# A three-layer graph kernel: code order at the ends of passes, and where the first columns of the edge pass are copied

## The diff under test

Three things are changed. TensorE's late code at the end of a pass is written twice: first for ordered targets, then for unordered ones, each under its own test. VectorE and TensorE load the flag, and VectorE also the number of sweeps, before the end-of-pass sweep and not after it, and the unordered chunks of VectorE become a loop. The target table is staged in four buffers instead of two; VectorE's columns of groups 0 to 3 of the edge pass are copied in 12 pieces of 16 columns, one after every second chunk of the target table, and ScalarE copies its columns of all four groups before the own terms.

```diff
--- before.py
+++ after.py
@@ -35,6 +35,7 @@
 EDGE_AHEAD = 4
 FULL_SLOT = SLOTS - 1
 OUT_BUFS = 3
+B_BUFS = 4
 COL_AHEAD = 3
 HALF = SLOTS // 2
 BY_DVE = 56
@@ -156,7 +158,7 @@
         due, lead, least, none_far = (hot_flat[0:1, at:at + n] for at, n in (
             (1024, (ROUNDS + 2) * SLOTS), (1280, G), (1536, 1), (1544, 1)))
         a_rows = onehot_t[:, :, :].rearrange("p k (c f) -> p k c f", f=H)[:, :, 0:CB, :]
-        b_rows = hidden[:, :, 0:CB, :]
+        b_rows = hidden[:, :, :, :].rearrange("p k (h c) f -> p (k h) c f", c=CB)
         u_cols = acc[D:2 * D, :]
         u_bytes = u_cols.bitcast(U8)
         U_BASE = nc.lookup_mloc(acc).addr + D * PARTITION_STRIDE
@@ -244,7 +246,7 @@
         a_stored_early = sem("a_stored_early")
         a_stored = {when: [sem(f"a_stored_{when}_{k}") for k in range(2)] for when in ("unordered", "last")}
         stats_step = sem("stats_step")
-        b_stored = [sem(f"b_stored_{k}") for k in range(2)]
+        b_stored = [sem(f"b_stored_{k}") for k in range(B_BUFS)]
         window_loaded = [sem(f"window_loaded_{k}") for k in range(2)]
         onehot_t_ready, expanded, messages_added, hidden_ready = (sem(n) for n in (
             "onehot_t_ready", "expanded", "messages_added", "hidden_ready"))
@@ -258,7 +260,7 @@
 
         def stored_chunks(sems, chunks):
 
-            return [(sems[k], 16 * len([c for c in chunks if c % 2 == k])) for k in range(2)]
+            return [(sems[k], 16 * len([c for c in chunks if c % len(sems) == k])) for k in range(len(sems))]
 
         def wait_first_rows(eng):
 
@@ -309,13 +311,26 @@
             eng.wait_ge(sweep_tab_ready, 1)
             return eng.value_load(ordered[0:1, 0:1], min_val=0, max_val=1)
 
-        def late_chunks(eng, body, chunks=CHUNKS):
-
-            with eng.If(is_ordered(eng) < 1):
-                for c in range(AHEAD):
-                    body(c, c % 2)
+        def late_either(eng, flag, body):
+
+            with eng.If(flag > 0):
+                body(range(AHEAD, CHUNKS), "last")
+            with eng.If(flag < 1):
+                body(range(AHEAD), "unordered")
+                body(range(AHEAD, CHUNKS), "last")
+
+        def late_chunks(eng, body, chunks=CHUNKS, flag=None):
+
+            with eng.If((is_ordered(eng) if flag is None else flag) < 1):
+                early_pairs(eng, body)
             for c in range(AHEAD, chunks):
                 body(c, c % 2)
+
+        def early_pairs(eng, body):
+
+            with eng.Fori(0, AHEAD, 2) as i:
+                for k in range(2):
+                    body(i + k, k)
 
         def for_chunks(eng, body):
 
@@ -324,12 +339,13 @@
                     body(i + k, k)
             body(CHUNKS - 1, 0)
 
-        def sweep(eng, body):
-
-
-
+        def count_sweeps(eng):
             eng.wait_ge(sweep_tab_ready, 1)
-            many = eng.value_load(sweep_tab[0:1, G - 1, 1:2], min_val=0, max_val=G * FAR)
+            return eng.value_load(sweep_tab[0:1, G - 1, 1:2], min_val=0, max_val=G * FAR)
+
+        def sweep(eng, body, many=None):
+
+            many = count_sweeps(eng) if many is None else many
             with eng.If(many > 0):
                 with eng.Fori(0, G) as g:
                     first = eng.value_load(sweep_tab[0:1, bass.ds(g, 1), 0:1].rearrange("p a b -> p (a b)"),
@@ -487,12 +503,11 @@
             for_groups(sp, fetch_rows("conv1"), {SLOTS - 1: lambda c, g: store_table(c, 0)})
             late_chunks(sp, store_table)
 
-            def store_chunk(table, rows, copied, stored):
-                def body(c, k):
-                    sp.wait_ge(copied, c + 3)
-                    sp.dma_start(table[bass.ds(c * CN, CN), :].rearrange("(b p) f -> p b f", p=P),
-                                 rows[:, k]).then_inc(stored[k], 16)
-                for_chunks(sp, body)
+            def store_targets():
+                for c in range(CHUNKS):
+                    sp.wait_ge(b_copied, c + 3)
+                    sp.dma_start(b_tab[c * CN:(c + 1) * CN, :].rearrange("(b p) f -> p b f", p=P),
+                                 b_rows[:, c % B_BUFS]).then_inc(b_stored[c % B_BUFS], 16)
             def store_source(c, k, stored):
                 sp.wait_ge(a_copied, c + 3)
                 sp.dma_start(a_tab[bass.ds(c * CN, CN), :].rearrange("(b p) f -> p b f", p=P),
@@ -842,6 +857,7 @@
             def sweep_sums(p, rows, messages=None):
 
                 s = sw[p]
+                many, flag = count_sweeps(dve), is_ordered(dve)
                 dve.wait_ge(added[p], G + 2)
                 dve.sem_inc(s["added"], 1)
 
@@ -859,8 +875,9 @@
                     window = sums(p)[0:rows, bass.ds(far_base(dve, g, j) * U, W)]
                     dve.tensor_tensor(window, ps_a[0:rows, 0, 0:W], window, ALU.add).then_inc(s["added"], 1)
                     dve.wait_ge(s["added"], n + 2)
-                sweep(dve, body)
+                sweep(dve, body, many)
                 dve.sem_inc(pass_done, 1)
+                return flag
 
             def take_column(out, col):
                 return dve.tensor_reduce(out.unsqueeze(2), col.unsqueeze(2), AX_X, ALU.max)
@@ -906,8 +923,8 @@
             dve.wait_ge(weights_loaded, 16 * 9)
             dve.wait_ge(table_stored["conv1"], 16 * STORES["conv1"])
             dve.sem_inc(scaled["conv1"], 2)
-            conv_sums("conv1", {3: lambda c, g: second_table(c, 0)})
-            late_chunks(dve, second_table)
+            flag = conv_sums("conv1", {3: lambda c, g: second_table(c, 0)})
+            late_chunks(dve, second_table, flag=flag)
 
             STEPS = 4
 
@@ -951,9 +968,9 @@
 
             dve.wait_ge(table_stored["conv2"], 16 * CHUNKS)
             dve.sem_inc(scaled["conv2"], 2)
-            conv_sums("conv2", {2: lambda c, g: finish_variance(update_x(c, 0), c, 1),
-                                3: lambda c, g: finish_shift(c, 1)})
-            late_lists(dve, update_list)
+            flag = conv_sums("conv2", {2: lambda c, g: finish_variance(update_x(c, 0), c, 1),
+                                       3: lambda c, g: finish_shift(c, 1)})
+            late_lists(dve, update_list, flag)
 
             dve.tensor_tensor(wself_sb[:, :], wab_sb[:, 0, :], wab_sb[:, 1, :], ALU.add).then_inc(wself_ready, 1)
             for s in range(SLOTS):
@@ -961,15 +978,23 @@
             make_onehot("edge", 0, 0)
             make_onehot("edge", 1, 1)
 
+            def column_piece(at):
+                g, first = at // EDGE_DVE, at % EDGE_DVE
+                end = first + VALUES
+                copy_edge_columns(dve, take_column, g, g, first, end, cols_by_dve if end == EDGE_DVE else None)
+
             dve.sem_inc(b_copied, 2)
+            dve.wait_ge(h_copied, CHUNKS + 2)
             for c in range(CHUNKS):
                 k = c % 2
                 dve.wait_ge(b_ready, c + 1)
-                if c >= 2:
-                    dve.wait_ge(b_stored[k], 16 * (c // 2))
-                dve.tensor_tensor(b_rows[:, k], ps_z[:, k, :].rearrange("p (b f) -> p b f", f=H),
+                if c >= B_BUFS:
+                    dve.wait_ge(b_stored[c % B_BUFS], 16 * (c // B_BUFS))
+                dve.tensor_tensor(b_rows[:, c % B_BUFS], ps_z[:, k, :].rearrange("p (b f) -> p b f", f=H),
                                   eb1_bc[:, :].unsqueeze(1).to_broadcast([P, CB, H]), ALU.add
                                   ).then_inc(b_copied, 1)
+                if c % 2 == 1:
+                    column_piece(c // 2 * VALUES)
 
 
             def make_onehot_t(g, s):
@@ -977,10 +1002,6 @@
                 dve.wait_ge(window_loaded[k], (uses(g, s, 2) + 1) * 32)
                 dve.tensor_scalar(onehot_t[:, k, :], rel_bc[:, k, :], pidx[:, 0:1], None,
                                   ALU.is_equal).then_inc(onehot_t_ready, 1)
-
-            def edge_columns(g, s):
-                copy_edge_columns(dve, take_column, g, s, 0, EDGE_FIRST)
-                copy_edge_columns(dve, take_column, g, s, EDGE_FIRST, EDGE_DVE, cols_by_dve)
 
             def add_messages(g, s):
                 k, n = s % 2, pool_tiles("edge", g, s)
@@ -1001,9 +1019,6 @@
                 make_onehot_t(g, g)
             for g in range(2):
                 add_messages(g, g)
-            for g in range(2, EDGE_AHEAD):
-                edge_columns(g, g)
-
             dve.wait_ge(acc_started["edge"], 2 + CHUNKS)
             dve.sem_inc(added["edge"], 2)
 
@@ -1050,11 +1065,10 @@
                 dve.wait_ge(s["gathered"], n * (16 * GT) + 16 * GT)
                 dve.tensor_tensor(hidden[:, 0], ps_e[:, 0, :].rearrange("p (c f) -> p c f", f=H),
                                   gath[:, 0], ALU.add).then_inc(s["messages"], 1)
-            sweep_sums("edge", H, sweep_messages)
-
-            with dve.If(is_ordered(dve) < 1):
-                for c in range(AHEAD):
-                    finish(c, c % 2)
+            flag = sweep_sums("edge", H, sweep_messages)
+
+            with dve.If(flag < 1):
+                early_pairs(dve, finish)
```

(31 more changed lines are left out.)

## The program it belongs to

```python
edge_index = jnp.stack([src, dst])              # 200000 edges, sorted by dst, 12500 nodes
h = jnp.maximum(_layernorm(x, axis=-1), 0.0)    # x: 12500 x 64
x = x + _L0_gnn_ref(h, edge_index, ...)         # two graph convolutions
h = jnp.maximum(_layernorm(x, axis=-1), 0.0)
x = x + _L1_gnn_ref(h, edge_index, ...)         # edge network, mean over a node's edges
...
def gcn_conv(x, edge_index, W, b, num_nodes):   # edges and self loops
    h = x @ W
    msg = h[src] * norm[:, None]
    out = jax.ops.segment_sum(msg, dst, num_segments=num_nodes)
    return out + b
...
# edge network: edges and self loops
edge_features = jnp.concatenate([x[src], x[dst]], axis=-1)
h = jax.nn.relu(edge_features @ W1 + b1)        # 128 -> 128
edge_out = h @ W2 + b2                          # 128 -> 64
agg = jax.ops.segment_sum(edge_out, dst, num_segments=n)
return agg / jnp.clip(counts, 1.0)[:, None]
```

## Baseline

| what | before |
|---|---|
| time, median of 3 runs | 5463.7 us (5463.6 to 5465.64) |
| the profiled execution, its own time | 5466.27 us |
| its span in the profile | 5464.5 us |
| busy: PE, DVE, ACT, POOL | 54%, 67%, 85%, 73% |
| ACT spare L1137 (columns of the edge pass) x13680 | 1364.9 us, 190 ns each |
| DVE spare L866 (columns of the edge pass) x8208 | 567.3 us, 139 ns each |
| DVE hidden L970 (a chunk of the target table), one | 0.69 us |
| granted TensorE clock, 3636 to 3736 us / 3736 to 3960 us | 0.59 / 0.81 |
| chain that ended last | POOL 47%, issue 20%, ACT 14%, PE 7%, DVE 6% |

### Its profile

How to read it: one execution, slowest core, us unless ns; L and a number is a source line. 1 busy time by engine, 2 the same in 40 slices (tenths; PEclk the granted TensorE clock), 3 DMA queues, 4 the chain that set the end, 5 groups by cost and what they waited for, 6 DMA issues and landing times.

```text
span 5464.5 us, 135262 instructions
## 1 busy us (share of the span) xinstructions
PE 2958.4 (54%) x16218; PEld 2622.2 (48%) x16219; DVE 3639.7 (67%) x33240; ACT 4644.7 (85%) x43064; POOL 3983.6 (73%) x4245
## 2 busy tenths in 40 slices
PE   4454444444444544445555545466666666666665
PEld 3344444444434434444444444465666655555655
DVE  5576666666666467777777666645777776666665
ACT  4898888888888699999999888848999998888886
POOL 2577777777777677777777777756777777777776
PEclk9665665555555565655555665657888888888788
DMA  2211111111111111111111111132333333333333
GB/s 53 45 29 30 30 30 30 30 30 30 30 30 30 28 28 31 34 34 34 34 34 34 34 34 34 34 96 74 96 94 94 96 93 93 92 92 92 91 89 85
DMA packets 296868, 290.61 MB, mean 53 GB/s; under 512 B 152771, under 2 KB 204211, under 8 KB 295496
## 3 DMA queue, kind: packets, MB, share of 16 engines
q0 software_dynamic: 132096, 181.14, 13.8%
q1 hardware_dynamic: 162622, 100.89, 6.7%
q10 hardware_dynamic: 1168, 0.30, 0.0%
HBM read 253.79 MB, written 28.25 MB: 52 GB/s over the span
## 4 chain that ended last, share of the span: by engine, by line
POOL 47%; issue 20%; ACT 14%; PE 7%; DVE 6%; DVEq 2%; ACTq 2%; DMA 1%; POOLq 0%; SPq 0%
POOL gath L609 47%; ACT hidden L1137 9%; ACT spare L1137 3%; PE ps_e L1461 3%; DVE spare L866 2%; DVEq L350 2%; ACTq L350 1%; PE ps_a L1349 1%; DVE hidden L866 1%; DVE onehot_t L978 1%; PE ps_e L1466 1%; DMA gath<-source_table,idx 1%; PE ps_z L1477 1%; DMA target_table<-hidden 0%; ACT acc L1132 0%
## 5 line engine op out<-in xcount | busy, mean ns | idle before, releaser
L609 POOL DMA_INDIRECT gath<-conv_table,idx x2736 | 2584.6, 945 | 882.3 <-issue 829.0
L1137 ACT ACTIVATE hidden<-acc 64x4 uint8 x28080 | 2763.5, 187 | 250.3 <-issue 238.0
L866 DVE TENSOR_REDUCE hidden<-acc 64x4 uint8 x21840 | 1589.4, 165 | 789.5 <-issue 785.3
L1349 PE MATMUL ps_a<-onehot,gath 128*64 128x128 f32 x5472 | 1233.5, 416 | 1494.0 <-DMA gath<-conv_table,idx 1046.5
L1349 PEld LDWEIGHTS ps_a<-onehot,gath 128*64 128x64 f32 x5472 | 1091.3, 222 | 1558.7 <-issue 929.8
L609 POOL DMA_INDIRECT gath<-source_table,idx x1392 | 1369.2, 984 | 474.1 <-issue 415.1
L1137 ACT ACTIVATE spare<-acc 64x4 uint8 x13680 | 1364.9, 190 | 35.7 <-issue 33.7
L1461 PE MATMUL ps_e<-b_win,onehot_t 128*128 128x128 f32 x3126 | 552.8, 349 | 545.7 <-DVE onehot_t L978 545.0
L816 DVE TENSOR_TENSOR onehot<-ps_a,rel_col 128x1024 f32<-128x1024 f32 x588 | 714.5, 1215 | 123.9 <-issue 115.4
L1461 PEld LDWEIGHTS ps_e<-b_win,onehot_t 128*128 128x128 f32 x3126 | 510.9, 256 | 581.6 <-issue 305.0
L866 DVE TENSOR_REDUCE spare<-acc 64x4 uint8 x8208 | 567.3, 139 | 159.4 <-issue 155.8
(11 more groups left out here) (139 smaller groups left out, 1657.0 us busy)
## 6 DMA issues: line engine op xcount, KB each, us to landing
rel_bc<-relative_targets_bf SPq DMA_DIRECT2D x196, 256.0 KB
gath<-conv_table,idx POOLq DMA_INDIRECT x2736, 2.4
gath<-source_table,idx POOLq DMA_INDIRECT x1392
b_win<-target_table SPq DMA_DIRECT2D x196, 64.0 KB
source_table<-onehot_t SPq DMA_DIRECT2D x25, 256.0 KB, 2.3
target_table<-hidden SPq DMA_DIRECT2D x25, 256.0 KB, 2.5
conv_table<-xt_sb SPq DMA_DIRECT2D x5, 640.0 KB, 7.7
conv_table<-xt_sb SPq DMA_DIRECT2D x25, 128.0 KB, 2.0
```

Of the source, the lines that this page charges most:

```text
L609: pool.indirect_dma_start(out=gath[:, s, c, 0:width], out_offset=None, in_=table, in_offset=bass.IndirectOffsetOnAxis(ap=idx[:, s, c:c + 1 ...
L866: return dve.tensor_reduce(out.unsqueeze(2), col.unsqueeze(2), AX_X, ALU.max)
L1137: return act.activation(out, col, ACT.Copy)
L1349: last = pe.matmul(ps_a[0:lhs.shape[1], k, 0:W], lhs, onehot[:, k, c, :], start=(c == 0), stop=(c == n - 1))
```

## Timing with the edit

About level: a run takes 0.38% less time than it did.

The changed kernel took 5441.25 us (median of 6 runs, 5437.38 to 5443.94), the kernel before 5461.98 us beside it (6 runs, 5457.48 to 5465.64): a ratio of 0.9962, 95% interval 0.9949 to 0.9975. That is 20.7 us less. Each kernel has one profiled execution, and it isn't always a typical one: that of the kernel before took 5466.27 us, 2.8 us above the median of its 24 later runs (5463.52).

What follows compares the result with a forecast made beforehand. GpSimd's gathers bound the long middle of each pass; at pass ends and the edge pass's start other engines are waited for. Sum: 16.0 + 3 + 1.5 + 2.5 - 1 = 22 us, giving 5441.7 us, range 5434 to 5451.

Steps and rivals of the forecast that it cites:

- ScalarE's columns: Start of the edge pass: column copies of groups 2 and 3 go into ScalarE's idle time, starting group 0 16.0 us earlier.
- End of conv1: After the first convolution: loads and the jump over unordered code leave the path to the next gathers, 3 us gained.
- End of conv2: After the second convolution: the jump now stands between source list and target table, still on the path; 1.5 us gained.
- The very end: End of the kernel: VectorE starts finishing sooner through an early flag and a short loop, 2.5 us gained.
- VectorE's pieces and the four buffers: Target table: column pieces between chunks barely fit TensorE's pace, charged 1 us; the fourfold buffer gives nothing.
- such slow groups: Edge pass: TensorE's clock stays low longer, some 40 groups take about 1 us more each, 5482 us; slower given 0.03.

## Looking back

### Why the prediction was right, and where one step missed

Forecast were 5441.7 us; 5441.25 were measured. The main cause is the one named, but one step missed. That the two numbers are half a microsecond apart is luck: 22 us were taken off a median of 5463.7 us, the measured gain is 20.7 us off 5461.98, and in it a gain that came to nothing, a cost that was put too low and two terms that were not in the sum nearly cancel.

**ScalarE's columns, 16 us: right, and the main cause.** Before the edge pass ScalarE was idle for 24.98 us while TensorE and VectorE made the target table, then took its part in the own terms (those of each node's own loop), and then copied the columns of groups 2 and 3 for 16.0 us while everything waited for group 0. Moving those copies into the idle time let group 0 be rectified 16.9 us sooner and ended GpSimd's longest wait for indices (18.4 us, now 6.3) 16.4 us sooner; from there gathers follow gathers to the end. With only that move undone the kernel took 5455.56 us, 14.3 more (12.8 counted from the kernel before beside each); with ScalarE's, VectorE's and the buffers' part alone and the code order as before, 5449.5 against 5463.52, 14.0 less.

**End of conv1, 3 us: right.** The loads and the jump over the unordered code were to go from in front of the late products. From the last add to the next pass's first gather: 15.75 us before, 12.62 now, 3.1 less.

**End of conv2, 1.5 us: the step that missed.** It was said that the jump over the unordered code moves to a place before the target table and leaves half of its gain. It left nothing: the late products came 3.2 us sooner after the last add (5.5 and 2.3 us), TensorE then stood for 2.7 us at the new place, the half microsecond left went in small steps on the way, and the first target chunk came 27.45 us after the last add before and 27.59 now. With the old order put back there alone, that idle time vanished and 5.6 us stood before the late products again, so the jump is 3.3 us of them.

**The very end, 2.5 us: right.** VectorE was to reach its last chunks sooner by the early flag and the short loop. Last add to end of span: 11.7 us before, 9.1 now.

**VectorE's pieces and the four buffers, 1 us lost: off in both parts.** VectorE now copies columns in 12 pieces between the 25 chunks of the target table, which are staged in four buffers and not two. The chunks were taken to be paced by TensorE at 1.72 us whatever the buffers do. With the pieces moved out and four buffers kept, the table took 41.6 us, against 43.5 with two: the timeline of the kernel before has VectorE waiting for stores of the target table, and the buffers save 1.9 us. The pieces, estimated to fit (3.1 us of VectorE in 3.44), cost 3.6 us: ahead of a piece between two chunks the trace has 0.55 to 1.14 us of issue, where 0.63 were assumed. Net 1.7 us, forecast 1. The kernel with the pieces moved out took 5437.24 us, 4.0 less than the changed kernel (5.6 counted from the kernel before beside each), with intervals that overlap.

**What the sum left out.** In the two profiled executions there are two more terms of opposite sign: 6.3 us less between GpSimd's wait and its last gather, and 3.0 us more from there to the last add. The first is mostly GpSimd and VectorE meeting: of the gathers after the wait, 141 took over 1.05 us before and 134 after, all but 4 in the two together while VectorE made a transposed one-hot; their excess over 0.945 us sums to 49.7 and 44.6 us. How much of it belongs to the change isn't shown. The kernel before took 1702.5 us for this stretch, and all five others that had such a wait, whichever parts of the change they had, 1696.2 to 1699.5.

The second is compute lagging behind the gathers. Group 100 is added 17 us after its last gather started in the kernel before, and 51 us after it in the changed kernel. The lag goes with VectorE's loop, which turns once in eight groups. Who waits from 3900 to 4300 us (us in total, times, longest), the kernel before and the changed one:

```profile
DVE onehot_t L978 <- issue: 15.1, 6, 2.7
```

```profile
DVE onehot_t L1003 <- issue: 28.9, 6, 5.1
```

At each turn VectorE stands for 2.4 to 2.7 us in the kernel before, and for 4.6 to 5.1 us in the changed one. The trace also records the transfers of instructions: in the kernel before there is one of 8 KB about 0.5 us after this idle time starts, with hardly any other in it, and in the changed kernel a second follows at every turn, about 2.5 us behind the first. ScalarE's waits for VectorE's sums in the same 400 us grow from 10.8 to 27.2 us, and a turn takes 72.5 us and not 68.4 (mean of five turns from about 3930 us on): 2.3 of these 4.1 us are the idle time at the turn itself, and the rest isn't broken down. The kernels with one part of the change alone (column part, or code order and flags) stand for 2.4 to 3.0 us at a turn and have lags of 19 and 15 us at group 100. The three with both parts but one piece put back (ScalarE's columns, VectorE's pieces, or TensorE's old order after conv2) stand for 4.6 to 5.3 us and have lags of 37, 42 and 48 us. So of the seven kernels the four with the second transfer are the four with the longer lag. That the place of VectorE's loop in its code decides on the second transfer is likely, and not shown.

The next gathers need a group's slot again after seven other groups, which is some 64 us (an estimate from 1696.2 us for 1321 gathers), so the lag held no gather up and cost only the last 3 us. The forecast had feared such slow groups, from TensorE's clock staying low once its idle stretch before group 0 was gone. The traces don't bear that reason out: with the column part alone this stretch was gone too, and TensorE was granted 0.82 from 3800 to 4300 us, as in the kernel before (the changed kernel 0.80), and its lag ran down.

With the code order and flags alone the kernel took 5453.48 us, 10.0 less, where the forecast's terms for them add up to 7. The surplus isn't in the edited places: the two profiled executions, 14.0 us apart, have 3.1 us of it in the own terms, where TensorE's clock rose sooner, and 4.6 us between GpSimd's wait and its last gather. The two parts' gains (14.0 and 10.0) add up to 24.0 and the whole brought 20.7; the changed kernel alone has the 3.0 us more between last gather and last add, which is about the difference, but no run separates that from the scatter of the medians.

### What to carry to other kernels

Look for work that one engine does just before everybody needs it, and for the same engine's idle time ahead of that; the gain is the work's length, as long as a buffered engine upstream waits at least as long. A jump over long code isn't removed by swapping the branches: it moves behind the code that runs, so swap where what follows has slack (the end of a pass with its tables stored, the end of the kernel), not where the same engine must run on. When two parts are put together, look again at what a turn of each long loop costs on every engine: here it rose from 2.5 to 4.8 us on VectorE in a loop that neither part alone had made slower. Before filling idle gaps of 1 us on a paced engine, count the issue time ahead of each piece, not only its busy time.

### What the runs showed of the hardware

A jump over unrolled code costs TensorE microseconds, and where it lands matters: 2.7 us in two stops (0.89, and 1.82 after five products) ahead of the target table; ahead of the late products 3.3 us (5.6 with the jump there, 2.3 without) and, in one kernel, a further stop of 1.95 us after five products. The trace has a transfer of 16 KB of instructions in or just before each of these stops (with the jump ahead of the late products at 3605.93 and 3608.92 us, for products that start at 3608.42 and go on at 3611.66), and none in the 2.3 us ahead of the late products of the changed kernel. The Trainium skill, "Runtime: NRT & Kernel Launch", section Instruction fetch mechanics, says that a taken branch whose target isn't in the window of fetched pages forces a fetch of the target page before execution goes on. By that rule the idle time should follow the jump, and the traces agree; a second stop a few instructions behind it would fit a landing close to a page's end, which no run here shows, only the second transfer.

A gather issued by GpSimd takes 0.94 us alone. When VectorE makes a transposed one-hot in that time it can take longer: in the kernel before 140 gathers that met one took 1.06 to 1.64 us, the median 1.3, while the 199 gathers that met only VectorE's other one-hot, made from two inputs, took 0.94 to 0.95 us. Timeline of the kernel after:

```profile
5423.60 1.30 POOL L624 DMA_INDIRECT gath<-source_table,idx  x1 [0.30 <-issue]
...
5424.03 0.75 DVE L1003 TENSOR_SCALAR onehot_t<-rel_bc,pidx 128x1024 f32<-128x1024 bf16 x1
```

So about 50 us of the edge pass hang on that meeting, though the one-hot itself is off the gathers' chain. The Trainium skill, "SBUF — State Buffer", section SBUF: two separate sides, says that VectorE in a two-port mode locks GpSimd out of the port by which it writes the descriptors of its DMAs. The trace agrees as far as it goes: 140 of the 141 long gathers of the kernel before overlap a transposed one-hot. That this operation runs in such a mode, no run here shows.

TensorE's clock changed stages that nobody edited: from the own terms' start to group 0, the kernels without ScalarE's columns in between took 36.9 us (old order after conv2) to 39.6 us (the changed kernel). TensorE was busy throughout the first 16 us of it at a granted 0.50 (1.2 GHz) in both; in the next 4 us it was granted 0.88 in the first and still 0.50 in the second, before both reached 1.00 (2.4 GHz).
